# Sorted part of a graph layer: hots made two steps ahead in four buffers, and a step that adds its own sums

**Profile.** The page is one execution under the profiler, slowest core; times in us unless marked ns, Lnnn a source line. Parts: engine busy times, 40 slices in busy tenths (PEclk is TensorE's granted clock), DMA queues, the critical chain, the costliest instruction groups (busy, mean ns, idle before and its releaser), DMA issues.

```text
span 2801.2 us, 72991 instructions
## 1 busy us (share of the span) xinstructions
PE 2075.8 (74%) x22421; PEld 1633.6 (58%) x22422; DVE 1776.9 (63%) x4178; ACT 1014.7 (36%) x1975; POOL 1383.9 (49%) x1341
## 2 busy tenths in 40 slices
PE   4566665347777777777688989999898888888880
PEld 1334443236666666656555567777777777777770
DVE  6989876247667776776678745555555555555545
ACT  1228875335555555555344422222212211111110
POOL 5678788766666667676122244433333333332300
PEclk9777776578889898898866679998889989888975
DMA  5222222271111111111155521111111111111119
GB/s 219 35 32 40 37 32 37 26 204 27 24 24 24 23 23 24 23 24 23 34 169 168 160 59 37 34 36 32 30 28 28 28 29 27 28 28 24 28 35 336
DMA packets 150472, 159.56 MB, mean 57 GB/s; under 512 B 41370, under 2 KB 117290, under 8 KB 150410
## 3 DMA queue, kind: packets, MB, share of 16 engines
q1 hardware_dynamic: 82632, 90.92, 10.4%
q0 software_dynamic: 52608, 42.08, 9.9%
q10 hardware_dynamic: 15170, 25.85, 2.4%
HBM read 103.83 MB, written 54.91 MB: 57 GB/s over the span
## 4 chain that ended last, share of the span: by engine, by line
PE 43%; DVE 17%; issue 16%; POOL 9%; DVEq 8%; DMA 5%; ACT 1%; SPq 0%; POOLq 0%; ACTq 0%
PE p_out L902 13%; PE p_sum L925 12%; PE p_sum L837 8%; POOL rows L527 4%; PE coefficients L893 4%; POOL message_sums L538 4%; DMA message_sums<-tile_sums,sum_rows 2%; DVEq L1314 2%; DVE edge_stats L1158 2%; DVE weighted L1324 2%; PE p_out L871 2%; PE p_out L875 1%; DVE edge_stats L1143 1%; DVEq L1393 1%; DVE node_table L1314 1%
## 5 line engine op out<-in xcount | busy, mean ns | idle before, releaser
L571 POOL DMA_INDIRECT rows<-h_rows,gather_rows x392 | 369.8, 943 | 690.7 <-PE p_tr L886 586.8
L527 POOL DMA_INDIRECT rows<-in_x,sorted_gather_rows x576 | 555.4, 964 | 248.6 <-issue 168.2
L837 PE MATMUL p_sum<-msg_hi,weighted 128*128 128x65 bf16 x2704 | 399.5, 215 | 176.6 <-DVE node_table L1314 115.8
L925 PE MATMUL p_sum<-msg_hi,same 128*128 128x64 bf16 x2344 | 362.7, 212 | 122.8 <-issue 83.3
L837 PEld LDWEIGHTS p_sum<-msg_hi,weighted 128*128 x2704 | 282.9, 105 | 213.2 <-issue 206.5
L902 PEld LDWEIGHTS p_out<-wpair,weighted 128*128 128x128 f32 x3136 | 390.5, 203 | 18.4 <-issue 5.5
L837 PE MATMUL p_sum<-msg_mid,weighted 128*128 128x64 bf16 x2704 | 400.0, 212 | 0.0
L837 PE MATMUL p_sum<-msg_lo,weighted 128*128 128x64 bf16 x2704 | 399.0, 208 | 0.0
L902 PE MATMUL p_out<-wpair,weighted 128*128 128x64 f32 x3136 | 384.9, 284 | 0.6 <-ACT msg_lo L710 0.6
L1387 DVE TENSOR_TENSOR weighted<-coefficients,hT 128x2048 f32<-128x2048 f32 x98 | 224.5, 2291 | 250.3 <-PE coefficients L893 250.3
L925 PE MATMUL p_sum<-msg_mid,same 128*128 128x64 bf16 x2344 | 361.1, 207 | 0.0
(11 more groups left out here) (204 smaller groups left out, 3816.4 us busy)
## 6 DMA issues: line engine op xcount, KB each, us to landing
segment_types<-in_edge_type SPq DMA_DIRECT2D x97, 192.0 KB, 2.9
message_sums<-weighted ACTq DMA_DIRECT2D x13, 980.0 KB, 15.8
node_table<-message_sums SPq DMA_DIRECT2D x6, 2080.0 KB
x_rows<-weighted SPq DMA_DIRECT2D x48, 256.0 KB
h_rows<-hb SPq DMA_DIRECT2D x48, 256.0 KB
weighted<-x_rows SPq DMA_DIRECT2D x48, 256.0 KB
out<-weighted ACTq DMA_DIRECT2D x48, 256.0 KB
rows<-in_x,sorted_gather_rows POOLq DMA_INDIRECT x576
```

The lines of the kernel that those rows point to most:

```text
L527: pool.indirect_dma_start(out=rows[b][:, u, e, :], out_offset=None, in_=x[:, :], in_offset=bass.IndirectOffsetOnAxis(ap=place, axis=0)).th ...
L571: pool.indirect_dma_start(out=rows1[b][:, u, :], out_offset=None, in_=h1_dram[:, :], in_offset=bass.IndirectOffsetOnAxis(ap=gidx[:, 0, t:t ...
L837: m = mm(step_sum[:, ds(half, 1), r, 0:w].rearrange("p k w -> p (k w)"), hot[:, ds(half, 1), at:at + P].rearrange("p k n -> p (k n)"), par ...
L925: m = mm(step1[:, ds(half, 1), r, :].rearrange("p k w -> p (k w)"), hot1[:, ds(half, 1), at:at + P].rearrange("p k n -> p (k n)"), part[b] ...
```

**Timings so far.**

- median of 3 runs: 2809.17 us (2804.07 to 2812.74)
- profiled execution, its own time: 2802.99 us
- its span: 2801.2 us
- busy share of the span: PE, PEld, DVE, ACT, POOL: 74%, 58%, 63%, 36%, 49%
- 128 x 512 hots (L1324): 676 of them, 416 ns each
- `msg_hi` matmuls of the steps (L837): 2704 of them, 215 ns each
- chain that ended last, PE p_sum L837: 8% of the span

**Computes.**

```python
h = jnp.maximum(_layernorm(x, axis=-1), 0.0)
pair_emb = jnp.concatenate([h[src], h[dst]], axis=-1)
hid = jax.nn.relu(pair_emb @ W1 + b1)
interaction = hid @ W2 + b2
gated = interaction * jax.nn.sigmoid(interaction @ Wg + bg)
summed = jax.ops.segment_sum(gated, src, num_segments=N)
counts = jax.ops.segment_sum(ones, src, num_segments=N)
x = x + summed / jnp.maximum(counts, 1.0)[:, None]
...                       # the second layer, with 32 relations, is untouched
```

**Patch.** The hots get four buffers in place of two (both halves of `weighted`, which is free in this part). In the loop step k makes the hots of step k + 2, which can be a step of the next segment or the one after; the group and the segment of that step are worked out from three neighbouring entries of the table of first groups. The hots of the first two steps are made ahead of the loop. The table sum of step k is added in iteration k, after a wait for that step's own matmuls, where before iteration k added the sums of step k - 1. The last add behind the loop and the matmul that cleared a bank ahead of it are gone. Eight padding entries of -1 at the end of the sorted list stand for hots past the last segment.

```diff
--- before.py
+++ after.py
@@ -119,7 +119,7 @@
         dec16, place_lo = (raw[k][:, :, :].rearrange("p c e -> p (c e)")[:, RT:RT + RT // 2].bitcast(F16) for k in range(2))
         starts = sb("starts", [P, NG])
         place_hi = sb("place_hi", [P, RT])
-        srt_node = sb("sorted_source", [P, RT])
+        srt_node = sb("sorted_source", [P, RT + 2 * TG])
         srt_idx = sb("sorted_gather_rows", [P, 2, RT], I32)
         first_group = sb("first_group", [1, RS * 8], U16)
 
@@ -131,7 +131,8 @@
         hT = [sb(f"hT{b}", [P, SE]) for b in range(2)]
         relb = [sb(f"segment_types{b}", [3 * RELS, SE], I32) for b in range(2)]
         rel_hot = [sb(f"rel_hot{b}", [3 * RELS, SE], BF16) for b in range(2)]
-        G = [sb(f"weighted{b}", [P, QB, SE]) for b in range(2)]
+        G_both = sb("weighted", [P, 2, QB, SE])
+        G = [G_both[:, b, :, :] for b in range(2)]
         msg1 = [sb(f"message1_{b}", [P, TG, D]) for b in range(2)]
 
 
@@ -161,7 +162,7 @@
 
 
 
-        g_flat = [G[b][:, :, :].rearrange("p q e -> p (q e)") for b in range(2)]
+        g_flat = [G_both[:, b, :, :].rearrange("p q e -> p (q e)") for b in range(2)]
 
         def g16(b, at, n, dt=F16):
             return g_flat[b][:, at:at + n].bitcast(dt)
@@ -182,7 +183,7 @@
         lo_hot = [t16(at + 256, 512).rearrange("p (k u n) -> p k u n", k=2, u=TG) for at in ring]
         hi_hot = [t16(at + 768, RT * 2).rearrange("p (u n) -> p u n", u=TG) for at in ring]
         assert ring[-1] + 768 + 2 * RT <= NG * R * W and 3 * KEYS + NG // 2 <= 1232 and 1232 + 2 * KEYS <= 2048
-        hot = g16(1, 0, 2048, BF16).rearrange("p (k n) -> p k n", k=2)
+        hot = G_both[:, :, :, :].rearrange("p b q e -> p (b q e)").bitcast(BF16).rearrange("p (k n) -> p k n", k=4)
         ZS = 1960
         zero = g_flat[0][:, 0:ZS]
         fin = [g_flat[b // 4][:, b % 4 * 512:(b % 4 + 1) * 512].rearrange("p (t f) -> p t f", f=D) for b in range(8)]
@@ -400,7 +401,7 @@
 
         def groups_of(engine, j):
             _, groups = nc.values_load_multi_w_load_instructions(
-                first_group[0:1, ds(j * 8, 2)], engines=[engine], min_val=0, max_val=NG - 1, skip_runtime_bounds_check_because=BOUNDS)
+                first_group[0:1, ds(j * 8, 3)], engines=[engine], min_val=0, max_val=NG - 1, skip_runtime_bounds_check_because=BOUNDS)
             return groups
 
         def kept(q, lo_tile=0, hi_tile=TG):
@@ -824,7 +825,8 @@
 
                 with pe.Fori(groups[0], groups[1] + 1) as g:
                     k = pe.snap(j + 1 + g)
-                    half = pe.snap(((k + 1) & 1).with_bounds(min_val=0, max_val=1))
+                    half = pe.snap((k & 1).with_bounds(min_val=0, max_val=1))
+                    quarter = pe.snap((k & 3).with_bounds(min_val=0, max_val=3))
                     pe.wait_ge(hot_ready, k)
                     pe.sem_inc(step_begun, 1)
                     pe.wait_ge(step_added, k)
@@ -835,15 +837,13 @@
                             for n, part in enumerate((msg_hi, msg_mid, msg_lo)):
                                 w = W if n == 0 else D
                                 m = mm(step_sum[:, ds(half, 1), r, 0:w].rearrange("p k w -> p (k w)"),
-                                       hot[:, ds(half, 1), at:at + P].rearrange("p k n -> p (k n)"), part[b][:, u, :],
+                                       hot[:, ds(quarter, 1), at:at + P].rearrange("p k n -> p (k n)"), part[b][:, u, :],
                                        start=(u == 0 and r == 0 and n == 0), stop=(u == TG - 1 and r == R - 1 and n == 2),
                                        skip_group_check=True)
                     m.then_inc(hot_used, 1)
 
             pe.wait_ge(scat_ready, FS)
-            pe.sem_inc(step_added, 1)
-
-            mm(p_sum[:, 512:512 + R * W], zero16[:, 0:P], zero16[:, :], start=True, stop=True).then_inc(hot_used, 1)
+            pe.sem_inc(step_added, 2)
 
             def sorted0(j, b, i):
                 n = j + FS
@@ -1273,15 +1273,19 @@
                                                 op0=ALU.add, op1=ALU.add))
                     done(v.tensor_scalar(srt_idx[:, k, :], pos[:, :], float(N - 1), None, ALU.min))
                     if k == 0:
-                        done(v.tensor_copy(srt_node[:, :], pos[:, :]))
-                done(v.tensor_copy(tmp_i[0][0:1, :], srt_node[0:1, :]))
+                        done(v.tensor_copy(srt_node[:, 0:RT], pos[:, :]))
+                done(v.memset(srt_node[:, RT:RT + 2 * TG], -1.0))
+                done(v.tensor_copy(tmp_i[0][0:1, :], srt_node[0:1, 0:RT]))
                 done(v.tensor_scalar(tmp_i[1][0:1, :], tmp_i[0][0:1, :], 9, None, ALU.arith_shift_right))
                 firsts = tmp_i[1][0:1, :].rearrange("p (s u) -> p s u", u=TG)
                 tab0 = first_group[0:1, :].rearrange("p (s k) -> p s k", k=8)
                 done(v.tensor_copy(tab0[:, :, 0:1], firsts[:, :, 0:1]))
                 done(v.tensor_copy(tab0[:, 0:RS - 1, 1:2], firsts[:, 1:RS, 0:1]))
                 done(v.memset(tab0[:, 0:1, 0:1], 0))
-                v.memset(tab0[:, RS - 1:RS, 1:2], NG - 1).then_inc(sorted_ready, 1)
+                done(v.memset(tab0[:, RS - 1:RS, 1:2], NG - 1))
+
+                done(v.memset(tab0[:, RS - 2:RS, 2:3], NG - 1))
+                v.tensor_copy(tab0[:, 0:RS - 2, 2:3], firsts[:, 2:RS, 0:1]).then_inc(sorted_ready, 1)
 
             def message(n, out_):
                 dve.wait_ge(gate_ready, n + 1)
@@ -1314,22 +1318,35 @@
                 v.tensor_tensor(tg, tg, step_sum[:, ds(half, 1), :, :].rearrange("p k r w -> p (k r) w"),
                                 ALU.add).then_inc(step_added, 1)
 
+            def segment_hots(quarter, g, first):
+                for u in range(TG):
+                    m = v.tensor_scalar(hot[:, ds(quarter, 1), u * GN:(u + 1) * GN].rearrange("p k n -> p (k n)"), iota512[:, :],
+                                        group_base[:, ds(g, 1)], srt_node[:, ds(first + u, 1)], ALU.add, ALU.is_equal)
+                m.then_inc(hot_ready, 1)
+
             def steps(j, groups):
-                low = groups[0]
-                with dve.Fori(low, groups[1] + 1) as g:
-                    k = dve.snap(j + 1 + g)
-                    other = dve.snap((k & 1).with_bounds(min_val=0, max_val=1))
-                    half = dve.snap(((k + 1) & 1).with_bounds(min_val=0, max_val=1))
-                    for u in range(TG):
-                        m = v.tensor_scalar(hot[:, ds(half, 1), u * GN:(u + 1) * GN].rearrange("p k n -> p (k n)"), iota512[:, :],
-                                            group_base[:, ds(g, 1)], srt_node[:, ds(j * TG + u, 1)],
-                                            ALU.add, ALU.is_equal)
-                    m.then_inc(hot_ready, 1)
-
-                    before = dve.snap((g - ((g - low + 127) >> 7)).with_bounds(min_val=0, max_val=NG - 1))
-                    dve.wait_ge(step_added, k)
+
+                high, high_next = groups[1], groups[2]
+                with dve.Fori(groups[0], high + 1) as g:
+                    k = dve.snap(j + g + 1)
+                    half = dve.snap((k & 1).with_bounds(min_val=0, max_val=1))
+                    quarter = dve.snap(((k + 2) & 3).with_bounds(min_val=0, max_val=3))
+
+                    groups_on = dve.snap((((high - g + 126) >> 7) + ((high_next - g + 127) >> 7)).with_bounds(min_val=0, max_val=2))
+                    segment_hots(quarter, (g + groups_on).with_bounds(min_val=0, max_val=NG - 1),
+                                 (j * TG + 2 * TG - groups_on * TG).with_bounds(min_val=0, max_val=RT + TG))
+                    dve.wait_ge(step_added, k + 1)
                     dve.wait_ge(hot_used, k)
-                    add_step(other, before)
+                    add_step(half, g)
+
+            def first_hots():
+
+                segment_hots(1, 0, 0)
+                _, groups = nc.values_load_multi_w_load_instructions(
+                    first_group[0:1, 0:2], engines=[mybir.EngineType.DVE], min_val=0, max_val=NG - 1,
+                    skip_runtime_bounds_check_because=BOUNDS)
+                on = dve.snap(((groups[1] + 127) >> 7).with_bounds(min_val=0, max_val=1))
+                segment_hots(2, on, (TG - on * TG).with_bounds(min_val=0, max_val=TG))
 
             def rest(j, b):
                 dve.wait_ge(msg_hi_ready, j + 1)
@@ -1364,10 +1381,8 @@
             over_front(front)
             dve.wait_ge(sorted_ready, 1)
             centre(FS + 3, 1, FS // 2 + 1)
+            first_hots()
             over_sorted(dve, sorted0)
-            dve.wait_ge(step_added, STEPS + 1)
-            dve.wait_ge(hot_used, STEPS + 1)
-            add_step((STEPS - 1) % 2, NG - 1)
             dve.wait_ge(step_added, STEPS + 2)
 
             invert(0, 0, 0)
```

**Estimate beforehand.** In the sorted part a loop through VectorE, ScalarE and TensorE sets the pace, with neither GpSimd nor TensorE full. 2.6 - 0.9 = 1.7 us a segment, 122 us over 72 segments; 2809 + 122 gives about 2930 us, between 2870 and 2975.

**After the run.** Slower: a run takes 4.3% more time than it did.

| | before | after |
|---|---|---|
| median | 2806.99 us (4 runs, 2804.07 to 2812.74) | 2929.65 us (4 runs, 2926.0 to 2933.06) |
| profiled execution's span | 2801.2 us | 2924.2 us |

The ratio is 1.0434, 95% interval 1.0412 to 1.0457: slower by 123 us.

A forecast was written before the change was run, and what follows sets the result against it.

The forecast's parts named there:

- The size of the added wait: VectorE's add waits for the segment's own last step, ending at 919.76; add at 920.32, tail 2.6 us later a segment.
- The size of the gain: Hots between tail and a segment's first step go; the step moves up to about 924.0, worth 0.9 us, not 2.1.
- the forecast's 1.7: Net loss a segment in the sorted part: 2.6 - 0.9 = 1.7 us; 72 segments give 122 us.
- The index arithmetic: Longer arithmetic ahead of each hot on VectorE takes about what three-step segments get back between steps from ready hots.
- The way to the other side: Early hots keep TensorE's last step hidden; only 0.9 us stays, 65 us in all, about 2745 us; faster 0.07.

**Why the time was forecast well, and which term was missing.**

The kernel became 123 us slower (2806.99 to 2929.65 us), and 2930 was forecast. The main cause is the wait for a step's own sums. Before, VectorE added the sums of the previous step, and so left a segment's loop while TensorE still ran its last step; that step ran beside the normalisation and message work that follows on VectorE, the tail. With the change the tail waits for that last step. With that one part undone, and the early hots, the four buffers and the index arithmetic kept, the kernel took 2746.42 us, 183 us less. The rest of the change by itself is thus a gain of 61 us (2807.38 to 2746.42).

The wait costs in two ways, and the forecast had only the first: it puts the last step's time on the loop, and it leaves TensorE idle, which lowers its clock. When TensorE was kept busy with matmuls of no other use and the wait left in place, the kernel took 2874.76 us. So 55 of the 123 us went with the clock, and 68 stayed. The direction and the delay of the tail were foreseen; that the total of 2930 us came out within a microsecond is luck, as the terms below show. They are means over the two-step segments between 700 and 1290 us of the span.

**The size of the added wait.** Forecast: 2.6 us a segment. The tail's start moved from 1.93 us ahead of the last step's end to 0.85 us behind it, 2.8 us. The next outputs (TensorE's product with W2, which opens its next segment) came only 2.4 us later, because they follow the tail's start by 3.51 us and no longer by 3.90. They also need the hidden layer's matmuls, which TensorE runs behind its last step. Before, they came 1.97 us after that step's end (3.90 - 1.93), and with both the lagged add and the shorter index arithmetic, where the tail ran 2.14 us ahead of it, 1.99 us after it. By these numbers the last step's end, and not the tail, was what held them before the change, so the tail could move by 0.4 us at no cost. The forecast let everything move by as much as the tail.

**The size of the gain.** Forecast: 0.9 us, not the full 2.1 us from hots to step, since TensorE's transposes end just before. The transposes are indeed what the first step follows. But the forecast left 0.65 us between the two (923.35 to 924.0), for which no run shows a need: the first matmul starts 0.20 us before the transposes' modelled end. And it was read from one segment, where the distance was 1.59 us, while the mean was 1.00. The two errors partly cancel; the gain is 1.2 us.

**The two steps.** They are 0.27 us shorter (5.46 to 5.19), which the forecast did not have. The cause stays open. It is not that the second step finds its hots ready: with equally early hots they took 5.43 us with the lagged add and 5.49 us with TensorE kept busy.

**The term that was missing.** The forecast let TensorE's outputs and transposes keep their length, and that step failed. They went from 1.59 to 2.35 us, 0.76 us a segment. TensorE is idle for 3.1 us before them, where it had 0.8 us, and the granted clock from 700 to 1300 us fell from 0.89 to 0.81, an average over its two levels of 1.2 and 2.4 GHz. In one segment the whole stretch ran at 0.50 and took 2.92 us. With 14 matmuls put into that idle time the outputs and transposes took 1.60 us again, the clock was 0.97 and the kernel was 55 us faster. The Trainium skill ("TensorE: Matmul & The Clock Gate", Part 1: The HAM clock gate) says that "the default state is throttled, and activity releases the throttle". By that rule an engine made to wait also works more slowly afterwards, and this run agrees, with 1.60 us in place of 2.35.

So the sum for two steps, +2.39 - 1.20 - 0.27 + 0.76 = +1.7 us, is the forecast's 1.7 by terms that cancel. With TensorE kept busy, where the missing term is gone and the two steps are back at 5.49 us, a two-step segment is only 1.1 us longer than before (11.11 against 10.02), and that is what the forecast's own two terms, the wait less the gain, are worth.

**The index arithmetic.** Forecast: it takes about as much as three-step segments get back between steps, so that they lose as much as the others. They lost 1.5 us (13.47 to 14.98), against 1.7. With the arithmetic taken out (and the hots made for the wrong groups and tiles for that) the kernel took 2913.94 us, 16 us less. In the profile it looks like more: VectorE's idle time before the hots that waits for no other engine grew to 204.3 us from 64.6. But in a segment of the changed kernel the last hots end at 916.81 and TensorE's last step at 916.17, and the add at 916.73 starts 0.56 us behind that step, as soon as it did before. Both bound it, so taking one away leaves the other.

**The way to the other side.** The forecast gave 2745 us for the case that TensorE's last step stays hidden, from a gain of 0.9 us in every segment. With the lagged add restored that case was made, and it took 2746.42 us. That it landed there is partly chance: the gain was 0.56 us in segments of two steps (10.02 to 9.46) and 1.2 us in those of three (13.47 to 12.26), and GpSimd's eight gathers, 10.4 us, are then the floor of the mean segment. With the index arithmetic taken away as well the kernel took 2745.88 us, no less.

**What to carry to other kernels.**

Before an add, a copy or a store is moved from one iteration later to its own iteration, look at what stands behind the loop: here the loop has two or three turns, and the lag of one step was what let the work behind it start under the last turn. Making operands earlier and taking results earlier are two changes; here the first made the kernel 61 us faster and the second 183 us slower, and they came in one diff. If TensorE gets a longer wait (here 3.1 us in place of 0.8), ask whether the work behind the wait becomes slower too, and read its clock in the stretch rather than in the whole span. Read a distance that a sum needs from many segments and not from one: here it was 1.59 us in the segment shown and 1.00 us on the mean.

**What the runs showed of the hardware.**

- TensorE's outputs and transposes, 12 small f32 matmuls, took 2.35 us on the mean behind a mean idle time of 3.1 us, and 1.59 us behind 0.8 us. In single segments they took 2.92 us at a granted clock of 0.50, 2.01 us at 0.76 and 1.59 us at 1.00, the first two both behind 3.3 us of idle time. 1.73 us of added matmuls in the gap, which left 1.37 us idle, brought them to 1.60 us, and adding work to the idle engine made the kernel 55 us faster.
- An indirect gather of 128 rows kept GpSimd 1.30 us with its issue (0.98 busy and 0.32 idle) where nothing held it up; eight a segment made a floor of 10.4 us for the mean segment, which showed only in the two kernels with the lagged add.
